# The low-half subtraction of the probabilities moved from GpSimd to VectorE, a quarter stage behind its shift

### Which function is being tuned?

```python
h = maximum(layernorm(x), 0)              # x: 4096 x 256 f32
q, k, v = h @ Wq.T, h @ Wk.T, h @ Wv.T    # 256 x 256 weights
scores = where(adj.T, q @ k.T, -1e30)     # 4096 x 4096
attn = where(adj.T, softmax(scores, axis=1), 0)
return x + attn @ v
```

### What does the change do?

The subtractions `p_lo = exp - p_hi` of all blocks but the last leave GpSimd's stream and join VectorE's. In stage i VectorE makes group 3 of block i-2 after the second mask of the first quarter, and group g-1 of block i-1 after the second mask of quarter g, each ahead of that quarter's group maximum. GpSimd still fills a group with -1e30 once its subtraction is done, and adds the residual. The last block's subtractions were on VectorE already.

```diff
@@ gpsimd
-            def split_p_lo(b, par, g):
-                pool.wait_ge(hi_ready, GROUPS * b + g + 1)
-                chunks = slice(g * GC, (g + 1) * GC)
-                pool.tensor_tensor(p_lo[:, chunks, :], score[par][:, chunks, :], p_hi[:, chunks, :],
-                                   ALU.subtract).then_inc(lo_ready, 1)
...
                 for g in range(GROUPS):
-                    if exists(i - 1) and not is_last(i - 1):
-                        split_p_lo(i - 1, 1 - par, g)
-                        if exists(i + 1):
-                            wait_alone(pool, lo_ready, GROUPS * (i - 1) + g + 1)
-                            fill(1 - par, g)
+                    if exists(i - 1) and exists(i + 1):
+                        wait_alone(pool, lo_ready, GROUPS * (i - 1) + g + 1)
+                        fill(1 - par, g)
@@ vector
+            def split_p_lo(b, par, g):
+                dve.wait_ge(hi_ready, GROUPS * b + g + 1)
+                chunks = slice(g * GC, (g + 1) * GC)
+                dve.tensor_tensor(p_lo[:, chunks, :], score[par][:, chunks, :], p_hi[:, chunks, :],
+                                  ALU.subtract).then_inc(lo_ready, 1)
@@ stage_1
                 mask(1, 1, 4)
                 mask(1, 1, 5)
+                split_p_lo(0, 0, 0)
                 shift(0, 0, 1)
                 mask(1, 1, 6)
                 max_over_group(1, 1, 1)
                 mask(1, 1, 7)
                 split_g_lo(2)
+                split_p_lo(0, 0, 1)
                 shift(0, 0, 2)
                 max_over_group(1, 1, 2)
                 max_over_group(1, 1, 3)
                 max_over_chunks()
+                split_p_lo(0, 0, 2)
                 shift(0, 0, 3)
 
             def last_stages(b, par):
 
                 max_over_partitions(b)
+                split_p_lo(b - 1, 1 - par, GROUPS - 1)
@@ stage
                     mask(i, par, 2 * g + 1)
+                    if g == 0:
+                        split_p_lo(i - 2, par, GROUPS - 1)
+                    else:
+                        split_p_lo(i - 1, 1 - par, g - 1)
                     max_over_group(i, par, g)
```

### What did one profiled run look like?

How to read it: one execution, slowest core, us unless ns; L and a number is a source line. 1 busy time by engine, 2 the same in 40 slices (tenths; PEclk the granted TensorE clock), 3 DMA queues, 4 the chain that set the end, 5 groups by cost and what they waited for, 6 DMA issues and landing times.

```text
span 859.8 us, 15575 instructions
## 1 busy us (share of the span) xinstructions
PE 786.0 (91%) x6726; PEld 683.3 (79%) x6726; DVE 738.3 (86%) x571; ACT 309.8 (36%) x223; POOL 399.3 (46%) x159
## 2 busy tenths in 40 slices
PE   6899999899898989989898998989989898998898
PEld 5788888688786878868687886868878687887777
DVE  6988998988888898888988888898888888889974
ACT  4672434234143323414234232413414333341362
POOL 4135556545362653545355263554546265254420
PEclk8999999999898999989899898989989899899989
DMA  8202100202020020201102020020202002000001
GB/s 283 48 1 50 43 21 13 62 2 74 1 73 3 13 62 0 73 0 38 35 0 73 0 73 0 12 61 0 73 0 66 7 0 74 1 26 1 26 1 37
DMA packets 79587, 30.66 MB, mean 36 GB/s; under 512 B 66496, under 2 KB 79552, under 8 KB 79552
## 3 DMA queue, kind: packets, MB, share of 16 engines
q1 hardware_dynamic: 79552, 30.15, 13.1%
HBM read 25.95 MB, written 4.19 MB: 35 GB/s over the span
## 4 chain that ended last, share of the span: by engine, by line
PE 77%; DVE 20%; issue 2%; ACT 1%; DMA 0%; DVEq 0%
PE seg_ps L762 34%; PE acc_ps L795 12%; PE acc_ps L796 11%; PE acc_ps L797 11%; DVE query_max L534 6%; DVE group_max L523 4%; DVE max_diag L536 3%; PE g_ps L751 2%; DVE score L517 2%; PE max_ps L778 2%; DVE score L544 1%; DVE stats L473 1%; PE seg_ps L795 1%; PE seg_ps L797 1%; PE seg_ps L796 1%
## 5 line engine op out<-in xcount | busy, mean ns | idle before, releaser
L310 POOL TENSOR_TENSOR p_lo<-score,p_hi 128x2048 f16<-128x2048 f32 x60 | 244.9, 4082 | 373.0 <-ACT p_hi L417 373.0
L411 ACT ACTIVATE score<-score,log_p_scale,a_norm 128x2048 f32<-128x2048 f32 x64 | 134.0, 2094 | 493.3 <-DVE score L544 493.3
L795 PE MATMUL acc_ps<-v_hi,p_hi 128*128 128x257 f16 x960 | 277.9, 289 | 0.0
L797 PE MATMUL acc_ps<-v_hi,p_lo 128*128 128x257 f16 x960 | 276.0, 287 | 0.0
L796 PE MATMUL acc_ps<-v_lo,p_hi 128*128 128x256 f16 x960 | 275.7, 287 | 0.0
L523 DVE TENSOR_REDUCE group_max<-score 128x256 f32<-128x2048 f32 x64 | 238.0, 3718 | 2.1
L517 DVE COPY_PREDICATED score<-edges,seg_ps 128x1024 f32<-128x1024 uint8 x128 | 167.0, 1307 | 74.7 <-PE seg_ps L762 74.5
L762 PE MATMUL seg_ps<-gT_hi,hT_hi 128*128 128x256 f16 x1024 | 195.5, 273 | 2.7 <-DVE score L517 2.7
L762 PE MATMUL seg_ps<-gT_lo,hT_hi 128*128 128x256 f16 x1024 | 195.5, 273 | 0.0
L762 PE MATMUL seg_ps<-gT_hi,hT_lo 128*128 128x256 f16 x1024 | 195.5, 273 | 0.0
L544 DVE TENSOR_TENSOR score<-score,max_ps 128x2048 f32<-128x2048 f32 x64 | 146.0, 2284 | 5.8 <-PE max_ps L778 4.3
(11 more groups left out here) (90 smaller groups left out, 469.3 us busy)
## 6 DMA issues: line engine op xcount, KB each, us to landing
edges<-in_adj SPq DMA_DIRECT2D x16, 1024.0 KB, 5.8
score<-in_x SPq DMA_DIRECT2D x8, 512.0 KB, 7.5
x_res<-in_x SPq DMA_DIRECT2D x16, 256.0 KB, 5.8
out<-y SPq DMA_DIRECT2D x15, 256.0 KB, 2.2
p_hi<-in_Wq SPq DMA_DIRECT2D x1, 256.0 KB, 3.7
p_hi<-in_Wk SPq DMA_DIRECT2D x1, 256.0 KB, 4.5
p_hi<-in_Wv SPq DMA_DIRECT2D x1, 256.0 KB, 4.7
out<-y SPq DMA_DIRECT2D x2, 128.0 KB, 1.7
```

Of the source, the lines that this page charges most:

```text
L310: pool.tensor_tensor(p_lo[:, chunks, :], score[par][:, chunks, :], p_hi[:, chunks, :], ALU.subtract).then_inc(lo_ready, 1)
L411: act.activation(group, group, ACT.Exp, bias=log_p_scale[:, 0:1], scale=a_norm[:, 0:1]).then_inc(exp_ready, 1)
L795: pe.matmul(sums_ps(b, t)[:, 0:D + 1], p_hi[:, c, tile], v_hi[:, c, 0:D + 1], start=(c == 0), stop=False)
L797: return pe.matmul(sums_ps(b, t)[:, 0:D + 1], p_lo[:, c, tile], v_hi[:, c, 0:D + 1], start=False, stop=(c == CHUNKS - 1))
```

### How long did it take before?

| | us |
|---|---|
| time, median of 3 runs | 863.18 (862.74 to 865.6) |
| span of the profiled execution | 859.8 |
| PE busy | 786.0 (91%) |
| DVE busy | 738.3 (86%) |
| ACT busy | 309.8 (36%) |
| POOL busy | 399.3 (46%) |
| `p_lo` subtraction on POOL, 60 of them, mean of one | 4.082 |
| the two-element max L534 on DVE: most stages / last stage | 3.9 / 0.17 |
| the diagonal multiplies L536 on DVE, a pair: steady / last stage | 2.01 / 0.48 |
| the shift L544 / a mask L517 / a group maximum L523, mean of one | 2.284 / 1.307 / 3.718 |
| PE's wait for L536, each steady stage | up to 4.0 |

### What did the forecast say?

VectorE was to bound the stage: 48.4 us of work plus waits for ScalarE made 52.2 us, 55.3 with half clock. Fourteen stages add 15 to 58 us; the middle gave 903 us, range 872 to 925.

### What happened to the run time?

Change in run time: +5.1%.

The changed kernel takes 905.92 us (median of 4 runs, 905.2 to 910.36) against 863.25 us for the kernel before timed with it: ratio 1.0512, 95% interval 1.048 to 1.0545. Its profiled execution has a span of 903.4 us.

A forecast was written before the change was run, and what follows sets the result against it.

The forecast's parts named there:

- The gain inside the change: At a stage's start, max 3.75 us and diagonal multiply 1.5 us shorter; TensorE then needs about 44 us a stage.
- The price on VectorE: Per steady stage, four subtractions of 2.29 us join VectorE, whose work comes to 48.4 us, before waits for ScalarE.
- The waits for ScalarE: VectorE idle before subtractions until high halves arrive: about 1.6 us for groups 0 and 2, 0.3 for group 1.
- The stage without clock effects: Steady stage bounded by VectorE, its work plus its waits for ScalarE: 52.2 us.
- The clock: Half clock behind TensorE's 4.8 us wait at the stage's start delays VectorE by 3.1 us, to 55.3, in most stages.
- The total: Whole kernel: fourteen stages add 15 to 58 us, the middle taken: 903 us, range 872 to 925.
- The other side: Waits for ScalarE overlap waits VectorE has anyway; stage closes at 48.4 us, time 825 us; any faster outcome given 0.12.

### Why was the prediction right, and where its sum was not?

**The main cause.** The change moved 4 x 2.29 = 9.2 us of work a stage onto VectorE, got 5.3 us back there, and placed three of the four subtractions where ScalarE's high halves aren't ready, which adds waits of 1.78, 0.45 and 1.68 us. VectorE, in order, then closes a stage in 52.0 us, or 53.9 where TensorE's scores come late at half clock; before, TensorE had closed it in 51.1 to 51.2, with its wait and its half clock included. Two interventions show it: with the three subtractions behind the group maximum, where the high halves are ready, the steady stage is 48.4 us and the kernel takes 845 us; with the subtractions half as wide and the waits left, it is 47.7 us and 830 us. The changed kernel itself is at 52.8 us on average and 906 us.

About half of the loss hangs on TensorE's late start of the scores. With the low half of the next block's projected queries made one group maximum (3.7 us) earlier on VectorE, and the same work there, TensorE starts the scores earlier, the alternation is gone and the kernel takes 883 us: 22.7 us of the 42.7 us come back (a ratio of 1.026 instead of 1.051).

**The gain inside the change: as forecast.** The forecast was that the two-element max and the diagonal multiply behind it get 3.75 and 1.5 us shorter, and that without the max's delay and the half clock behind it TensorE needs about 44 us a stage. The two-element max took 3.92 us because it ran into GpSimd's subtraction of group 3 (415.62 to 419.69; the max ended at 419.71). With that subtraction on VectorE the max takes 0.17 us and TensorE's 4.0 us wait behind it is gone. Moved alone, the subtraction of group 3 brought the kernel from 861 to 775 us and each stage from the third on to TensorE's bare 44.04 us. The Trainium skill, page "SBUF — State Buffer", section "Who interferes with whom", has VectorE's two-port mode and GpSimd exclude each other for a whole instruction on a shared pair of SBUF ports. The end times here agree; which mode the max ran in, the trace does not show. The diagonals took 2.01 us for a pair beside a fill that only writes, and 0.48 without it; both rows are from the timeline before:

```profile
419.75 2.01 DVE L536 TENSOR_SCALAR max_diag<-ident,query_max 128x128 f32<-128x128 f32 x2
419.81 1.80 POOL L305 MEMSET score<- 128x2048 f32 x1
```

**The price on VectorE: each term close, the sum helped by offsets.** 2.288 us was measured for one subtraction, 2.29 forecast from the last block's. The Trainium skill, page "VectorE: DVE Perf Modes", section "The TRN2 errata — SBUF-src ops pay a fixed extra latency per instruction", has 2291 ns measured for an f32 `tensor_tensor` add of 2048 elements a partition; the trace agrees. The waits for ScalarE were put at 1.6, 0.3 and 1.6 us and are 1.78, 0.45 and 1.68. The stage without clock effects was put at 52.2 us and is 52.0. The forecast's own terms, 48.4 us of work and 3.5 of waits, add up to 51.9. Measured, they are some 47.5 us of work with its small gaps (47.1 busy), 3.9 to 4.0 of waits for ScalarE and 0.5 for the turned maxima, which the sum did not have: the work was put 0.9 us too high, and the waits too low by as much.

**The clock: right in kind, too large in size.** The forecast charged 3.1 us to most stages, for half clock behind a wait of some 4.8 us at the stage's start. The wait is 4.58 us, the granted clock behind it 0.53, that is half of 2.4 GHz for most of the stretch. But it happens at the start of every second stage only, and costs 1.9 us, not 3.1: from the first score to the turning of the maxima TensorE took 7.44 us instead of 5.25, so the turned maxima came 2.2 us later, and the rest of the stage gave 0.3 us of that back. That price is the difference between the two kinds of stage; no run set the clock by itself. In the other stages the clock falls behind the accumulators' wait of 2.8 us (0.67), the weighing runs late, the wait at the next start shrinks to 3.25 us and the clock behind it stays at 1.00. VectorE doesn't need that weighing sooner, so that fall is free.

**The total was hit by two errors that offset, and that is luck.** The forecast of 903 us was 14 equal stages at 2.9 us more; the kernel took 905.9. The eleven steady stages grew by only 1.7 us each, 18.7 in all. The other 25 us lie where a steady stage's balance doesn't hold: stage 1 grew by 6.4 us, stage 2 by 8.8, stage 3 by 4.2, the last full one by 4.4, the part ahead by 1.4. In stages 1 and 2 the subtractions come onto VectorE with little to get back: the max took 1.67 and 0.17 us there already before the change. Stage 1 gets three of them, 6.9 us, and VectorE waits for nobody in it, before or after. The kernel with the low half of the projected queries made earlier shows the same split: its steady stage equals that of the kernel before (51.13 against 51.10 us), yet it takes 883 us against 861.

**The other side.** The forecast named a way to a faster time: the waits for ScalarE overlap waits that VectorE has anyway, the stage closes at 48.4 us of work and the kernel takes 825 us. It did not happen: VectorE's waits in front of the masks, 74.5 us before, fell to 11.8 us, but 54.7 us for the high halves came in. With the waits for ScalarE removed by order the steady stage was 48.4 us on average. The match is in part chance, as it holds 47.5 us of work, a wait of 0.5 us for the turned maxima and two slower stages. The kernel then took 845 us and not 825, mostly because the first stages got longer and not shorter: up to the head of stage 3 it needs 176.1 us, the kernel before 161.8.

### What carries over to other kernels?

Before a whole class of instructions is moved to another engine, find the one that collides: here a single subtraction of four held up the critical two-element max, and moving it alone gave 10%, while moving all four cost 5%. An engine at 86% that is to take more work needs two sums: the work that it gains, and the waits that its in-order stream meets at the place of insertion. Where another engine needs 4.3 us from its input to the operand it delivers, 4.3 us of other work must stand in between; here the two masks gave 2.5, and a group maximum more removed the wait. And make a steady stage's sum separately from the first and last stages, which can carry more than half of the difference.

### What did the runs show of the hardware?

- A VectorE instruction held up by GpSimd shows as busy, not idle: 3.92 us for two elements a partition, against 0.17 us free. A duration far above that of the same instruction elsewhere in the trace is the sign to look for. A fill that only writes does it too: at the head of stage 1 of the kernel before the same max took 1.67 us beside one and ended at 81.66, the fill at 81.64.
- A wait's length alone did not decide TensorE's clock: behind waits of 4.58 us the granted clock was 0.53, behind 3.25 us it was 1.00, behind one of 2.81 us 0.67 and behind one of 2.71 us 1.00. Stages of the same code settled into an alternation, 52.0 and 53.9 us, that lasted to the end of the steady part.
